# Second edge stage and first node stage of a four-layer graph network as one program, with counted waits on scatters

### What does this kernel compute?

```python
edge_index_t = jnp.stack([src, dst], axis=1)
h = jnp.maximum(_layernorm(x, axis=-1), 0.0)
x = x + _L0_gnn_ref(h, L0_gnn_W, L0_gnn_a, edge_index_t)     # ends in elu(h_prime / rowsum)
h = jnp.maximum(_layernorm(x, axis=-1), 0.0)
x = x + _L1_gnn_ref(h, edge_attr_16, src, dst, ...)
...
def _L1_gnn_ref(node_feat, edge_feat, src, dst, ...):
    e = (edge_feat @ We1 + be1) @ We2 + be2
    msg = jax.nn.relu(e + node_feat[src])
    pooled = jax.ops.segment_sum(msg, dst, num_segments=node_feat.shape[0])
    h = (1.0 + eps) * node_feat + pooled
    h = jax.nn.relu(_bn(h @ Wm1 + bm1, g1, b1, m1, v1)) @ Wm2 + bm2
    return _bn(h, g2, b2, m2, v2)
```

### What does the change do?

`edges1` and `nodes1` become one block, `edges1_nodes1`, without a barrier between them. All turns of both parts are written out (no loop). Each engine has its edge part and then its node part. SyncE issues the loads of `x` and of the first sums table for the first node groups as soon as it has issued the edge loads; the loads of the second sums table wait until as many scatters have landed as that node group needs. These counts are computed in the preparation, from the lowest target of each edge group. GpSimd keeps its order of gathers and scatters; its node part, the bias addition, follows the last scatter.

In the edge part, `u = sums / weight` is one broadcast product, the positive part of elu is taken by VectorE, and the reciprocal root is ScalarE's Ln and Exp with one Newton step on VectorE, as in the node part. The node part's rings of `x`, `t1`, `done` and `base` have four places (before eight), those of `t0` and `x1` eight. `mid` and `hT` share memory with edge tiles. The zeroing of the third sums table goes along with the edge loads and no longer waits for scatters. The first sums table is zeroed in 36 transfers instead of 9.

```diff
-FIRST_CHUNKS = 9
+FIRST_CHUNKS = 36
...
+def in_turn(groups, stages, ring):
+
+    for t in range(groups + max(lag for lag, _ in stages)):
+        for lag, function in stages:
+            if 0 <= t - lag < groups:
+                function(*divmod(t - lag, ring))
...
-            edges1(nc, g)
-            nodes1(nc, g)
+            edges1_nodes1(nc, g)
...
+    dve.tensor_scalar(q.node[:, :], q.node[:, :], q.low[:, 0:1], q.landed[:, 0:1], ALU.is_ge, ALU.mult
+                      ).then_inc(q.reach_ready, 1)
+    dve.wait_ge(q.low_turned, 1)
+    link.done(dve.tensor_reduce(q.until[:, :], pT[0:NODE_GROUPS, P:P + EDGE_GROUPS], AXX, ALU.max))
...
+    dve.tensor_copy(g.sums_needed[:, :], pT[0:1, 2 * P:2 * P + NODE_GROUPS])
...
-        if beyond(i, b, RING):
-            act.wait_ge(s.scattered, (16 * J) * (RING * (i - 1) + b + 1))
-        to, of = view(s.total[:, b, :, :])
+        total_free(act, s, i, b)
+        to, of = view(s.total[:, total_slot(s, i, b), :, :])
...
+TOTALS = RING
...
+        x = sb("x", [P, RING, J, D])
+        t0 = sb("t0", [P, NR, J, D + 1])
+        t1 = sb("t1", [P, RING, J, D])
+        x1 = sb("x1", [P, NR, J, D])
+        done = sb("done", [P, RING, J, D])
+        base = sb("base", [P, RING, J, D])
...
+                dve.tensor_tensor(u[:, b % 2, :, :], rows[:, :, 0:D],
+                                  e_inv[:, :].rearrange("p (j o) -> p j o", o=1).to_broadcast([P, J, D]),
+                                  ALU.mult).then_inc(e_u_ready, 1)
...
+                def load_t1(grp):
+
+                    if grp < NODE_GROUPS:
+                        sums = sp.value_load(g.sums_needed[0:1, grp:grp + 1], min_val=16 * J,
+                                             max_val=16 * J * EDGE_GROUPS)
+                        sp.wait_ge(s.scattered, sums)
+                        sp.sem_inc(sums_seen, 1)
+                        sp.dma_start(t1[:, grp % RING, :, :], rows(g.T[1], grp)).then_inc(loaded1[grp % RING], 16)
...
+                in_turn(EDGE_GROUPS, [(0, load_edges), (0, zero_next)], RING)
+                for grp in range(NR):
+                    load_t0(grp)
+                    if grp < RING:
+                        load_x(grp)
+                for grp in range(RING):
+                    load_t1(grp)
+                in_turn(NODE_GROUPS, [(1, reload), (6, reload_t1), (10, store)], NR)
...
             def _(pool):
                 pool_edges(pool, s, g, 1, used=(add_ready,))
 
+                def add_bias(i, b):
+                    grp = NR * i + b
+                    pool.wait_ge(x1_ready, grp + 1)
+                    if grp >= RING:
+                        pool.wait_ge(out_ready, grp - RING + 1)
+                    pool.tensor_tensor(base[:, grp % RING, :, :], x1[:, b, :, :], g.c2[:, :, :], ALU.add
+                                       ).then_inc(base_ready, 1)
+
+                in_turn(NODE_GROUPS, [(6, add_bias)], NR)
...
+                edges1_on_vector(dve)
+                nodes1_on_vector(dve)
```

More of the change, by code:

```diff
@@ L348, in prepare @@
     q.bounded = sb("bounded", [EDGE_GROUPS, GROUP])
+    q.low = sb("low", [EDGE_GROUPS, 1])
+    q.low_int = sb("low_int", [EDGE_GROUPS, 1], I32)
+    q.node_int = sb("node_int", [EDGE_GROUPS, NODE_GROUPS], I32)
+    q.node = sb("node", [EDGE_GROUPS, NODE_GROUPS])
+    q.landed_int = sb("landed_int", [EDGE_GROUPS, 1], I32)
+    q.landed = sb("landed", [EDGE_GROUPS, 1])
+    q.until = sb("until", [NODE_GROUPS, 1])
     part = sb("part", [P, J], I32)
@@ L531, in rest_of_products @@
                  ).then_inc(q.reach_turned, 1)
+    pe.wait_ge(q.reach_ready, 2)
+    pe.transpose(pT[0:NODE_GROUPS, P:P + EDGE_GROUPS], q.node[:, :], g.ident[0:EDGE_GROUPS, 0:EDGE_GROUPS]
+                 ).then_inc(q.low_turned, 1)
+    pe.wait_ge(q.until_ready, 1)
+    pe.transpose(pT[0:1, 2 * P:2 * P + NODE_GROUPS], q.until[:, :], g.ident[0:NODE_GROUPS, 0:NODE_GROUPS]
+                 ).then_inc(q.until_turned, 1)
 def rest_of_constants(dve, g, q, pT, p12):
@@ L1040, in _, with later, edges1_nodes1 @@
                                             (2, norm)])
[L1043 to L1064, removed]
+TOTALS = RING
+NR = 8
+QUAD = 4
+def later(i, b, count):
+    return not isinstance(i, int) or NR * i + b >= count
+def edges1_nodes1(nc, g):
     with ExitStack() as ctx:
-        s = edge_space(nc, ctx, "edges1", [(g.T[0], g.src)], D)
+        s = edge_space(nc, ctx, "edges1", [(g.T[0], g.src)], D, TOTALS)
         s.equal_ready = s.to_ready
         sb, sem = s.sb, s.sem
+        banks = s.ps("banks", 8)
+        u = sb("u", [P, 2, J, D])
+        ex = sb("exp", [P, 2, J, D])
+        pos = sb("pos", [P, 2, J, D])
         x_rows = sb("x_rows", [P, RING, J, D])
[L1071 to L1075, removed]
         feat = sb("feat", [P, RING, J * 16])
@@ L1079, in edges1 @@
         msg = sb("msg", [P, 2, J, D])
[L1080 to L1085, removed]
+        w = norm_space(sb, J)
@@ new lines, in edges1_nodes1 @@
+        e_loaded = [sem(f"edge_loaded{b}") for b in range(RING)]
+        x = sb("x", [P, RING, J, D])
[4 more added lines that the diff above has]
+        base = sb("base", [P, RING, J, D])
+        guard = sb("guard", [P, NR, J])
+        inv = sb("inv", [P, NR, J])
+        stats = sb("row_stats", [P, NR, J, 6])
+        spot = sb("row_spot", [P, 1])[0:1, 0:1]
+        diff = sb("mean_diff", [P, QUAD * J])
@@ new lines, in edges1_nodes1 @@
+        both = sb("mean_sum", [P, NR // QUAD, QUAD * J])
+        var = sb("row_var", [P, NR // QUAD, QUAD * J])
+        log = sb("log_var", [P, QUAD * J])
+        seed = sb("root_seed", [P, QUAD * J])
+        tmp = sb("root_tmp", [P, QUAD * J])
+        rstd = sb("row_rstd", [P, NR, J])
+        shift = sb("row_shift", [P, NR, J])
+        h = sb("h", [P, 2, J, D])
+        hT = msg[:, :, :, :].rearrange("p k j d -> p k (j d)")
+        mid = s.equal[:, :, :].rearrange("p k n -> p (k n)")[:, 0:4 * GROUP].rearrange(
+            "p (k f n) -> p k f n", k=2, f=2)
@@ new lines, in nodes1_on_vector, with inverses, inverse_ahead, inverse_last @@
+        def nodes1_on_vector(dve):
+            inv_chain, var_chain, root_chain = Chain(inv_steps, 2), Chain(var_steps, 4), Chain(root_steps, 3)
+            def inverses(lo, n):
+                slot = lo % NR
+                at = slice(slot, slot + n)
+                for grp in range(lo, lo + n):
+                    dve.wait_ge(loaded0[grp % NR], 16 * (grp // NR + 1))
+                batch = lo // QUAD
+                inv_chain.begin()
+                inv_chain.done(dve.tensor_scalar(guard[:, at, :], t0[:, at, :, D], 1e-37, None, ALU.max))
+                inv_chain.wait(dve, batch)
+                inv_chain.done(dve.reciprocal(inv[:, at, :], guard[:, at, :]))
+                inv_chain.wait(dve, batch)
+                inv_chain.end()
+            def inverse_ahead(i, b):
+                grp = NR * i + b
+                if grp % QUAD == QUAD - 1:
+                    inverses(grp - QUAD + 1, QUAD)
+            def inverse_last(i, b):
+                first = NODE_GROUPS // QUAD * QUAD
+                if NR * i + b == first:
+                    inverses(first, NODE_GROUPS - first)
+            def scale_sums(i, b):
+                grp = NR * i + b
+                if grp >= 2:
+                    dve.wait_ge(exp_ready, grp - 1)
+                    dve.wait_ge(pos_ready, grp - 1)
+                else:
+                    dve.wait_ge(e_exp_ready, EDGE_GROUPS)
+                    dve.wait_ge(e_pos_ready, EDGE_GROUPS)
+                dve.tensor_tensor(u[:, b % 2, :, :], t0[:, b, :, 0:D],
+                                  inv[:, b, :].rearrange("p (j o) -> p j o", o=1).to_broadcast([P, J, D]),
+                                  ALU.mult).then_inc(u_ready, 1)
+            def add_pos(i, b):
+                grp = NR * i + b
+                dve.wait_ge(u_ready, grp + 1)
+                dve.wait_ge(loaded[grp % RING], 16 * (grp // RING + 1))
+                if grp >= 2:
+                    dve.wait_ge(x1_ready, grp - 1)
+                else:
+                    dve.wait_ge(e_x1_ready, EDGE_GROUPS)
+                dve.scalar_tensor_tensor(out=pos[:, b % 2, :, :], in0=u[:, b % 2, :, :], scalar=0.0,
+                                         in1=x[:, grp % RING, :, :], op0=ALU.max, op1=ALU.add).then_inc(pos_ready, 1)
+            def add_exp(i, b):
+                grp = NR * i + b
+                dve.wait_ge(exp_ready, grp + 1)
+                dve.wait_ge(pos_ready, grp + 1)
+                if grp >= NR:
+                    dve.wait_ge(normed, grp - NR + 1)
+                    dve.wait_ge(base_ready, grp - NR + 1)
+                dve.scalar_tensor_tensor(out=x1[:, b, :, :], in0=ex[:, b % 2, :, :], scalar=1.0,
+                                         in1=pos[:, b % 2, :, :], op0=ALU.min, op1=ALU.add).then_inc(x1_ready, 1)
+            def moment(i, b):
+                grp = NR * i + b
+                dve.wait_ge(x1_ready, grp + 1)
```

(171 more changed lines are left out.)

506 lines of the change are left out of this document (181 added, 325 removed).

### Where does the old version spend its time?

The page is one execution under the profiler, slowest core; times in us unless marked ns, Lnnn a source line. Parts: engine busy times, 40 slices in busy tenths (PEclk is TensorE's granted clock), DMA queues, the critical chain, the costliest instruction groups (busy, mean ns, idle before and its releaser), DMA issues. The chain is left out here.

```text
span 4459.6 us, 77503 instructions
## 1 busy us (share of the span) xinstructions
PE 3195.4 (72%) x17577; PEld 2599.5 (58%) x17577; DVE 2954.3 (66%) x13121; ACT 2217.0 (50%) x4761; POOL 2822.9 (63%) x2366
## 2 busy tenths in 40 slices
PE   1434433446666558886999989979999587777799
PEld 1433333335555435554666666659999476666698
DVE  3766666567666579996655555546666577777577
ACT  1322222224333358886544444436666254444698
POOL 5777777768888722222777777743434488887443
PEclk9666666666666579998999999989999678787899
DMA  8444444446666666764576667767777133333687
GB/s 301 99 88 94 91 88 94 87 101 153 141 150 152 141 213 211 214 211 127 129 153 147 145 151 153 145 143 239 244 244 240 44 43 43 42 42 41 195 272 235
DMA packets 440652, 651.69 MB, mean 146 GB/s; under 512 B 75786, under 2 KB 229534, under 8 KB 439288
## 3 DMA queue, kind: packets, MB, share of 16 engines
q1 hardware_dynamic: 282344, 468.85, 32.4%
q0 software_dynamic: 156800, 154.58, 24.5%
q10 hardware_dynamic: 1296, 26.16, 1.4%
HBM read 364.71 MB, written 284.62 MB: 146 GB/s over the span
## 5 line engine op out<-in xcount | busy, mean ns | idle before, releaser
L687 POOL DMA_INDIRECT sums<-edges_total,edges_scatter_to x784 | 1239.5, 1581 | 317.6 <-issue 227.7
L147 DVE BATCH_NORM_STATS2 edges_stats<-edges_rows 128x6 f32<-128x128 f32 x980 | 215.3, 281 | 572.6 <-DMA edges_rows<-x,edges_index 275.5
L849 PE MATMUL edges_p_tail<-edges_msg,edges_equal 128*128 128x256 f32 (+1 forms) x1960 | 421.7, 385 | 97.2 <-ACT edges_msg L1436 66.6
L672 POOL DMA_INDIRECT edges_rows<-sums,edges_index x392 | 388.7, 992 | 153.0 <-issue 114.0
L197 ACT ACTIVATE edges_rows<-edges_rows,edges_shift,edges_rstd 128x128 f32<-128x128 f32 x980 | 392.1, 481 | 185.0 <-DVE edges_shift L183 128.1
L849 PEld LDWEIGHTS edges_p_tail<-edges_msg,edges_equal 128*128 128x128 f32 x1960 | 372.1, 242 | 189.1 <-issue 92.7
L672 POOL DMA_INDIRECT edges_rows<-x,edges_index x392 | 378.4, 965 | 150.2 <-issue 116.1
L672 POOL DMA_INDIRECT edges_rows<-in_x,edges_index x392 | 375.6, 958 | 142.5 <-issue 122.8
L849 PE MATMUL edges_p_tot<-edges_msg,edges_equal 128*128 128x129 f32 (+1 forms) x1960 | 410.0, 399 | 10.0 <-issue 6.3
L849 PEld LDWEIGHTS edges_p_tot<-edges_msg,edges_equal 128*128 128x128 f32 x1960 | 397.7, 311 | 20.8 <-issue 16.6
L2083 POOL DMA_INDIRECT dst_rows_ahead<-sums,dst_index x196 | 185.7, 947 | 322.2 <-SPq L2068 271.7
(11 more groups left out here) (275 smaller groups left out, 8526.2 us busy)
## 6 DMA issues: line engine op xcount, KB each, us to landing
sums<-zeros SPq DMA_DIRECT2D x192, 264.0 KB
nodes_t<-sums SPq DMA_DIRECT2D x196, 258.0 KB, 2.8
nodes_t<-sums SPq DMA_DIRECT2D x98, 512.0 KB, 3.7
sums<-zeros ACTq DMA_DIRECT2D x9, 2838.0 KB, 35.9
sums<-zeros SPq DMA_DIRECT2D x192, 133.0 KB
sums<-zeros SPq DMA_DIRECT2D x192, 132.0 KB
nodes_t<-sums SPq DMA_DIRECT2D x98, 256.0 KB, 3.9
x<-nodes_done SPq DMA_DIRECT2D x98, 256.0 KB, 4.0
```

The source lines that it names most:

```text
L147: ins = dve.bn_stats(stats[:, k, :], x)
L672: pool.indirect_dma_start(rows[:, b, j, :], None, of[:, :], bass.IndirectOffsetOnAxis(ap=index[:, b, j:j + 1], axis=0)).then_inc(s.gathere ...
L687: pool.indirect_dma_start(table[:, :], bass.IndirectOffsetOnAxis(ap=s.to[:, b, j:j + 1], axis=0), s.total[:, b, j, :], None, compute_op=AL ...
L849: ins = pe.matmul(to(j), pairs(s.equal[:, b % 2, :], k)[:, j * P:(j + 1) * P], messages(k), start=(k == j), stop=(k == J - 1))
```

### How fast was the old version?

| | |
|---|---|
| median of 3 runs | 4461.44 us (4461.04 to 4462.56) |
| profiled execution, its time | 4461.34 us |
| its span | 4459.6 us |
| PE busy | 3195.4 us (72%) |
| VectorE (DVE) busy | 2954.3 us (66%) |
| ScalarE (ACT) busy | 2217.0 us (50%) |
| GpSimd (POOL) busy | 2822.9 us (63%) |
| mean DMA rate | 146 GB/s |

### What did the forecast say?

GpSimd was taken to bound the edge stretch and VectorE the node stretch, so mainly the wait between them would go: 4461.4 - 45 (that wait) - 6 (unrolled turns) + 2 (finer zeroing) = 4412 us, range 4394 to 4430.

### Did it help?

The edit cost 1.6% of the run time.

The changed kernel took 4533.56 us (median of 4 runs, 4530.33 to 4536.47), the kernel before 4461.24 us beside it (4460.73 to 4462.56): a ratio of 1.0161, 95% interval 1.0144 to 1.0179. It is 72 us slower. The profiled execution has a span of 4530.5 us, 70.9 us over the 4459.6 us of before.

The account below looks back on a forecast made before the run.

Parts of the forecast that it names:

- The seam: Between edge and node work: VectorE's wait for last scatters, stage close and loads goes, saving 45.9 us less about 1.
- 34.4 us of filling: Start of the node part: time from VectorE's first node work to the first output, read from the trace before.
- the close rival: At the first output: GpSimd's first bias addition, behind its last scatter, ready about 1568.8 against output due near 1574.
- stays too: Node stretch: VectorE, busy 354.18 of 376 us, keeps its work after the change.
- rings of four still leave three turns for a load: Node part: the smaller buffer rings still give each load three turns to arrive; no cost was added for them.
- The edge arithmetic: Edge part: new arithmetic on VectorE and ScalarE, both below 71% busy, gains nothing because GpSimd is full.
- The finer first zeroing: Start of the kernel: zeroing the first sums table in more transfers costs perhaps 2 us.
- Written-out turns: Node stretch, where VectorE idles 22 us: dropping loop registers and branches gains 6 us.
- The strongest way to the other side: Node stretch: unrolling, smaller rings and later bias addition lengthen 98 turns by 0.6 us, ending at 4470 us; slower: 0.04.

### Why was the prediction wrong?

The forecast was 4412 us (4394 to 4430), faster with a chance of 0.93; measured were 4533.6 us. The main cause: in the changed kernel a ring of four buffers for the bias sums, instead of eight, moved GpSimd's bias addition onto VectorE's mixing instruction (`h*eps + t1`). Mixing then took 1.758 us (median) instead of 0.745, over 1.5 us in 89 of 98 node groups, and the node outputs took 548.1 us from first to last instead of 470.0. Releasing that addition by the `x1` of four groups later, and nothing else, brought the kernel to 4452.7 us. In the kernel before, otherwise unchanged, making that addition wait for the output addition of four groups back, as the ring of four does, raised the time from 4458.6 to 4535.3 us. Two smaller costs stood beside this one: the edge product as one broadcast operation, and the first zeroing in 36 transfers. With all three undone (the addition released later, the product as four operations, 9 transfers) the kernel took 4412.7 us.

Point by point:

- **The seam, 45.9 us less 1: VectorE's idle time between its last edge work and its first node work goes.** Right in size, not in what sets the end. VectorE's node work followed its edge work at once, and last scatter to first output fell by 47.4 us. The forecast had VectorE's own 34.4 us of filling decide when the first output comes; in fact the output waited for GpSimd, in the changed kernel and also with the three costs undone. There the first output came 47.3 us earlier than in the kernel before, but since VectorE's last edge addition also came 7.5 us earlier, from that addition on only 39.9 us were saved. That the total agrees is in part luck.
- **GpSimd as the close rival at the first output: ready some 5 us early, or up to 5 us late.** Right in kind. VectorE waited 8.42 us for the first bias addition (5.22 us with the three costs undone), as the last scatters issued under node loads waited 3.1 to 4.4 us for the group before them instead of about 2.6. The margin of 5 us had also left out that GpSimd waits 1.8 us for its last scatter to land and needs 1.4 us for the addition itself.
- **VectorE's node work "stays too", and rings of four still leave three turns for a load.** This is the step that failed. The work did stay, and the node turn was 4.82 us with small rings once the addition was moved; but the ring of four was weighed only as time for a transfer, not as what now releases GpSimd's addition. The forecast took VectorE's turn of 4.8 us over as if no other engine could lengthen an instruction, and put the collision at nothing; it cost 77 to 81 us. The trace of before already held the warning: at 1592.36 us, beside such an addition, a product took 1.07 us instead of 0.69.
- **The edge arithmetic "should buy nothing".** It cost 26 to 28 us. GpSimd was rightly read as full, but its issues are not of fixed length: an issue that started while VectorE was in an operation with two SBUF inputs was longer. In the changed kernel the second and third scatter of a group took 2.01 and 1.80 us, in the kernel before 1.59 and 1.56; with the broadcast product as four one-tensor operations alone the kernel fell by 28.3 us.
- **The finer first zeroing, 2 us.** Mis-sized: 11 to 13 us, measured by setting 9 transfers back. The forecast put too little on the time that ScalarE's queue needs per transfer; 36 held it for 48.0 us where 9 held it for 9.66.
- **Written-out turns, 6 us gained.** At most about 3 us: with the three costs undone the node outputs took 466.9 us against 470.0, and no run changed the turns alone.
- **The strongest way to the other side, 4470 us with turns 0.6 us longer.** It named smaller rings and a later bias addition of GpSimd, and the turns did become 0.81 us longer. It named the written-out turns as a cause too, which they were not, and gave no reason why the later addition would lengthen a turn; it was given too small a chance, and stood without the edge part and the zeroing.

The 4412.7 us with the three costs undone is the forecast's number. That agreement is closer than its terms: that kernel has 9 transfers, so it does not pay the 2 us that the forecast adds, and the 6 us for written-out turns came out as 3 at most. What the run does show is that the gain, 48.5 us against the kernel before beside it, was there once these costs were gone, and that what failed is what the forecast took as unchanged.

### What carries over to other kernels?

A ring is also a schedule: making it shorter changes which event releases the next instruction on another engine, so look in the trace at what will run beside it then. If the neighbour is a two-tensor operation of VectorE and the released one a tensor operation of GpSimd, price the collision per turn (here 0.8 us by 98) before the seam that the ring pays for. Where GpSimd's issues of indirect DMA set the pace, look at which operation of VectorE is under way when each issue starts, and treat a change there as a change on the critical path. Count transfers, not only bytes, where a queue must drain before a barrier.

### What did the runs show of the hardware?

- Mixing (two SBUF tensors, 128x512 float32) took 0.745 us alone and 1.758 us when a GpSimd addition had begun 0.37 us earlier; it ended 0.55 us after the addition. The addition, which began during another two-tensor operation of VectorE, took 1.58 us instead of 1.27. The four moments instructions (one tensor each) kept their 0.87 us beside an addition, and the addition its 1.27 us; the short instruction of VectorE right behind them took 0.53 to 0.64 us instead of 0.16 to 0.18.
- A scatter issue of GpSimd was lengthened by what VectorE had under way at its start. With 0.45 to 0.7 us of a 128x512 operation on two SBUF tensors left, 39 issues took 1.92 to 2.08 us; with none under way, 107 took 1.55 to 1.65 us, including those during which one began. VectorE's operation was not lengthened: 0.68 to 0.69 us.
- For 25.5 MB of zeros (36 x 709.5 KB, or 9 x 2838 KB) the queue of ScalarE took 1.07 us per transfer when there were 9 and 1.33 us when there were 36.
